# Differential attention: VectorE turns query tiles 1 and 3 of an item instead of 0 and 2, and PV is cut 1, 3, 1, 3

### Which function is being tuned?

```python
# X (2, 1024, 128), Wq and Wk (16, 128, 128), Wv (16, 128, 64), Wo (1024, 128)
Q = jnp.einsum('bse,hec->bhsc', X, Wq) + bq[None, :, None, :]
K = jnp.einsum('bse,hec->bhsc', X, Wk) + bk[None, :, None, :]
V = jnp.einsum('bse,hed->bhsd', X, Wv) + bv[None, :, None, :]
Q1, Q2 = (Q[..., :d], Q[..., d:])
K1, K2 = (K[..., :d], K[..., d:])
A1 = jnp.einsum('bhqd,bhkd->bhqk', Q1, K1) * s
A2 = jnp.einsum('bhqd,bhkd->bhqk', Q2, K2) * s
P = jax.nn.softmax(A1, axis=-1) - lam * jax.nn.softmax(A2, axis=-1)
O = jnp.einsum('bhqk,bhkd->bhqd', P, V)
Y = jnp.transpose(O, (0, 2, 1, 3)).reshape(B, S, -1) @ Wo + bo
```

### Which lines change?

VectorE turns tiles 1 and 3, in steps 4 and 6; TensorE (with ScalarE's evictions) turns tiles 0 and 2, in steps 3 and 5, beside tiles 4 to 7 as before. PV's eight pieces are cut over steps 3, 4, 5, 6 as 1, 3, 1, 3 where they were 3, 1, 3, 1, so that each step has either a turn and one piece or three pieces. The counters of the blocks' trip through DRAM are rewritten for any number of tiles, with two semaphores by parity of the tile's running number, and the sums' transfer `spread_r` is issued ahead of the first store of blocks.

```diff
@@ -332,7 +332,7 @@
         block = ctx.enter_context(nc.Block())
         last0 = 2 * H0
 
-        BY_DVE = (0, 2)
+        BY_DVE = (1, 3)
         BY_PE = tuple(i for i in range(8) if i not in BY_DVE)
 
         def turned(n, s):
@@ -459,24 +459,26 @@
 
             def store_blocks(n, i):
 
-                sp.wait_ge(s_bt_ok, 2 * n + i + 1)
-                if n >= 1:
-                    sp.wait_ge(s_ptr_dma[(n - 1) % 2], 64 * ((n - 1) // 2 + 1))
+                c = len(BY_DVE) * n + i
+                sp.wait_ge(s_bt_ok, c + 1)
+                if c >= 2:
+                    sp.wait_ge(s_ptr_dma[c % 2], 32 * (c // 2))
                 for j in range(4):
-                    sp.dma_start(ptd[i].rearrange("(m p) (b c) -> p m b c", m=4, b=4)[:, :, j, :],
-                                 stage[i][32 * j:32 * j + 32, :].rearrange("p (m c) -> p m c", m=4)).then_inc(s_ptw_dma, 16)
+                    sp.dma_start(ptd[c % 2].rearrange("(m p) (b c) -> p m b c", m=4, b=4)[:, :, j, :],
+                                 stage[c % 2][32 * j:32 * j + 32, :].rearrange("p (m c) -> p m c", m=4)).then_inc(s_ptw_dma, 16)
 
             def load_turned(n, i):
 
-                sp.wait_ge(s_ptw_dma, 64 * (2 * n + i + 1))
+                c = len(BY_DVE) * n + i
+                sp.wait_ge(s_ptw_dma, 64 * (c + 1))
                 if n >= 2:
                     sp.wait_ge(s_pv_mm, n - 1)
                 elif n == 1:
                     sp.wait_ge(s_wprep_ev, 6)
                 at = 4 * BY_DVE[i]
                 for k in range(2):
-                    sp.dma_start(PT[2 * n % 3][k][:, at:at + 4, :, :], ptd[i].rearrange(
-                        "p (b k c q) -> p b k c q", b=4, k=2, c=4)[:, :, k, :, :]).then_inc(s_ptr_dma[n % 2], 16)
+                    sp.dma_start(PT[2 * n % 3][k][:, at:at + 4, :, :], ptd[c % 2].rearrange(
+                        "p (b k c q) -> p b k c q", b=4, k=2, c=4)[:, :, k, :, :]).then_inc(s_ptr_dma[c % 2], 16)
 
             def swap_q(m):
 
@@ -512,11 +514,10 @@
                     sp.dma_start(bv_b[:, :], a["L0_attn_bv"].rearrange("h (o d) -> o (h d)", o=1).to_broadcast([128, H0 * D0])).then_inc(s_ld_l0, 16)
                     load_rest()
                 if own:
-                    store_blocks(n, 0)
                     spread_r(n, 0)
-                    load_turned(n, 0)
-                    store_blocks(n, 1)
-                    load_turned(n, 1)
+                    for i in range(len(BY_DVE)):
+                        store_blocks(n, i)
+                        load_turned(n, i)
 
 
             sp.wait_ge(s_wprep_ev, 3)
@@ -825,7 +826,7 @@
                 if p == 0:
                     prev, tile = (n, s - 4) if s >= 4 else (n - 1, s + 4)
                     if tile in BY_DVE:
-                        act.wait_ge(s_bt_ok, 2 * prev + BY_DVE.index(tile) + 1)
+                        at_least(act, s_bt_ok, len(BY_DVE) * prev + BY_DVE.index(tile) + 1 if prev >= 0 else 0)
                     else:
                         at_least(act, s_tr_mm, turned(prev, tile) + 2)
                 A.activation((E1, E2)[p][s % 4], PS[:, bank:bank + 2, :].rearrange("p a b -> p (a b)"), ACT.Exp,
@@ -836,7 +837,7 @@
 
                 half = s // 4
                 act.wait_ge(s_tr_mm, turned(n, s) + i + 1)
-                if s in (1, 4) and i == 0:
+                if s in (0, 4) and i == 0:
                     at_least(act, s_pv_mm, n - 1 + half)
                 at = s % 4 * 4
                 A.activation(PT[(2 * n + half) % 3][i][:, at:at + 4, :, :].rearrange("p b k q -> p k b q"),
@@ -1180,12 +1181,13 @@
 
             def turn_blocks(n, i):
 
+                c = len(BY_DVE) * n + i
                 dve.wait_ge(s_sub_ok, 8 * n + BY_DVE[i] + 1)
-                if n == 0:
+                if c < 2:
                     dve.wait_ge(s_xt_mm, 4)
                 else:
-                    dve.wait_ge(s_ptw_dma, 64 * (2 * n + i - 1))
-                V.transpose(stage[i].rearrange("p (m k q) -> p k m q", m=4, k=8),
+                    dve.wait_ge(s_ptw_dma, 64 * (c - 1))
+                V.transpose(stage[c % 2].rearrange("p (m k q) -> p k m q", m=4, k=8),
                             E1[BY_DVE[i]].rearrange("p (k m q) -> p k m q", m=4, k=8)).then_inc(s_bt_ok, 1)
 
             def keep_v(v):
@@ -1233,8 +1235,8 @@
                         add_out(n - 2)
                     if s == 2 and nxt and own:
                         low_q(n + 1)
-                    if own and s in (3, 5):
-                        turn_blocks(n, s // 2 - 1)
+                    if own and s - 3 in BY_DVE:
+                        turn_blocks(n, BY_DVE.index(s - 3))
                     if (n, s) == (1, 5):
                         weights_of_rows()
                     if (n, s) == (3, 2):
@@ -1575,7 +1577,9 @@
                 if j == 0:
                     pe.wait_ge(s_v_ev, 4 * (n // 4) + 2 * b + 2)
                 if j == 0:
-                    pe.wait_ge(s_ptr_dma[n % 2], 64 * (n // 2 + 1))
+                    c = len(BY_DVE) * n + len(BY_DVE) - 1
+                    for i in range(2):
+                        pe.wait_ge(s_ptr_dma[i], 32 * ((c - i) // 2 + 1))
                 if j % 4 == 0:
                     pe.wait_ge(s_tr_ev, turned(n, 7) + j // 4 + 1)
                 vt = v_slot(h // 2, b, j // 4)[:, j % 4, 64 * (h % 2):64 * (h % 2) + 64]
@@ -1655,7 +1659,7 @@
             def tok(v, i):
                 return v[:, i * 128:i * 128 + 128]
 
-            PIECES = {3: (0, 1, 2), 4: (3,), 5: (4, 5, 6), 6: (7,)}
+            PIECES = {3: (0,), 4: (1, 2, 3), 5: (4,), 6: (5, 6, 7)}
             for n in range(-1, last0 + 1):
                 prv, own, nxt = n >= 1, 0 <= n < last0, n + 1 < last0
                 for s in range(8):
```

### What did one profiled run look like?

The page is one execution under the profiler, slowest core; times in us unless marked ns, Lnnn a source line. Parts: engine busy times, 40 slices in busy tenths (PEclk is TensorE's granted clock), DMA queues, the critical chain, the costliest instruction groups (busy, mean ns, idle before and its releaser), DMA issues.

```text
span 1615.2 us, 27425 instructions
## 1 busy us (share of the span) xinstructions
PE 1473.3 (91%) x9967; PEld 590.8 (37%) x9967; DVE 1380.3 (85%) x2107; ACT 1203.0 (74%) x1911; POOL 973.6 (60%) x655
## 2 busy tenths in 40 slices
PE   5899999999999999999999999986676999999985
PEld 2333433343334333443334333334531222222224
DVE  6788988998899989998999889888778999999846
ACT  4777888888888888888888888864343888888871
POOL 2789988888888888888888888870022001111101
PEclk9999999999999999999999999988787999999996
DMA  4333333343234323332343333320000110000001
GB/s 123 81 91 92 104 82 81 101 109 86 76 100 109 91 76 103 104 94 77 98 108 89 81 93 106 92 66 1 1 21 20 35 32 12 16 15 15 16 15 33
DMA packets 155504, 110.77 MB, mean 69 GB/s; under 512 B 32246, under 2 KB 143771, under 8 KB 155371
## 3 DMA queue, kind: packets, MB, share of 16 engines
q1 hardware_dynamic: 155370, 109.03, 25.7%
HBM read 53.82 MB, written 34.87 MB: 55 GB/s over the span
## 4 chain that ended last, share of the span: by engine, by line
PE 63%; DVE 13%; issue 11%; ACT 8%; POOL 4%; DMA 1%; SPq 1%; POOLq 0%; DVEq 0%; ACTq 0%
PE PS L1557 18%; PE PS L1569 13%; PE PS L1583 9%; PE PS L1944 4%; PE PS L1626 4%; PE PS L1607 4%; ACT ering L831 3%; DVE nmx L1136 3%; DVE region L1156 2%; PE PS L1907 2%; PE PS L1928 2%; ACT region L855 2%; PE PS L1643 2%; DVE mxp L1463 2%; PE PS L1597 2%
## 5 line engine op out<-in xcount | busy, mean ns | idle before, releaser
L1136 DVE TENSOR_REDUCE nmx<-PS 128x1 f32<-128x1024 f32 x512 | 620.1, 1216 | 76.5 <-PE PS L1558 75.6
L831 ACT ACTIVATE ering<-PS,nmx 128x1024 f32<-128x1024 f32 x512 | 571.4, 1118 | 112.0 <-DVE nmx L1136 110.9
L643 POOL TENSOR_TENSOR ering<-ering 128x1024 f32<-128x1024 f32 x256 | 604.0, 2359 | 21.4
L1557 PE MATMUL PS<-region 64*128 64x512 f16 x1536 | 403.8, 380 | 24.7 <-ACT ering L831 19.3
L1558 PE MATMUL PS<-region 64*128 64x512 f16 x1536 | 403.9, 380 | 0.0
L641 POOL TENSOR_SCALAR ering<-ering,rho 128x1024 f32<-128x1024 f32 x256 | 286.6, 1119 | 152.2 <-DVE rho L1145 151.3
L1463 DVE TENSOR_REDUCE mxp<-PS 128x2 f32<-128x1024 f32 x256 | 304.0, 1220 | 41.2 <-PE PS L1928 37.5
L1043 ACT ACTIVATE ering<-PS 128x1024 f32<-128x1024 f32 x256 | 260.7, 1026 | 75.2 <-PE PS L1907 67.4
L1569 PE MATMUL PS<-ident,ering 128*128 128x128 f32 x1536 | 253.2, 288 | 8.8 <-ACT t L842 5.1
L1569 PEld LDWEIGHTS PS<-ident,ering 128*128 128x128 f32 x1536 | 162.8, 142 | 194.5 <-issue 105.1
L1557 PEld LDWEIGHTS PS<-region 64*128 64x128 f16 x1536 | 112.4, 94 | 297.4 <-ACT ering L831 131.8
(11 more groups left out here) (290 smaller groups left out, 1831.7 us busy)
## 6 DMA issues: line engine op xcount, KB each, us to landing
ptd<-t SPq DMA_DIRECT2D x256, 128.0 KB, 2.4
region<-region SPq DMA_DIRECT2D x64, 256.0 KB, 3.6
t<-ptd SPq DMA_DIRECT2D x44, 256.0 KB, 3.5
region<-ptd SPq DMA_DIRECT2D x44, 256.0 KB, 3.5
va<-ptd SPq DMA_DIRECT2D x20, 256.0 KB, 3.4
acc<-ptd SPq DMA_DIRECT2D x20, 256.0 KB, 3.6
osb<-scr SPq DMA_DIRECT2D x32, 128.0 KB, 3.3
rcp<-scr SPq DMA_DIRECT2D x32, 128.0 KB, 3.2
```

The source lines that it names most:

```text
L643: P.tensor_tensor(e1, e1, e2, ALU.subtract).then_inc(s_sub_ok, 1)
L831: A.activation((E1, E2)[p][s % 4], PS[:, bank:bank + 2, :].rearrange("p a b -> p (a b)"), ACT.Exp, bias=nmx[:, 2 * s + p:2 * s + p + 1], s ...
L1136: V.tensor_reduce(nmx[:, 2 * s + p:2 * s + p + 1], PS[:, bank:bank + 2, :].rearrange("p a b -> p (a b)"), AX.X, ALU.max, negate=True).then ...
L1557: MM(PS[:, bank, :], top[0:64, ql, q], KT[b][0:64, p, kl, :], start=(j == 0), stop=(j == 2))
```

### What were the times without the change?

| | |
|---|---|
| median of 3 runs | 1616.31 us (1613.55 to 1618.24) |
| the profiled execution, its own time | 1616.98 us |
| its span in the trace | 1615.2 us |
| busy: TensorE matmul, VectorE, ScalarE, GpSimd | 1473.3, 1380.3, 1203.0, 973.6 us |
| granted TensorE clock, mean | 0.963 |
| chain that ended last | PE 63%, DVE 13%, issue 11%, ACT 8%, POOL 4% |
| query projection of two items that follow one another, start in the trace | 599.87 and 632.40 us |

### Did it help?

Slower: a run takes 0.61% more time than it did.

The changed kernel takes 1625.35 us (median of 4, 1623.89 to 1626.29) beside 1614.93 us for the kernel before on the same chips (1613.46 to 1618.24). The ratio is 1.0061, 95% interval 1.0041 to 1.0081: slower by 0.6%, 10.4 us. The profiled execution took 1626.29 us, its span is 1624.5 us, the mean granted clock 0.963 as before.

The account below looks back on a forecast made before the run. TensorE was taken as the bound, except at step 3's query chain. 0.54 us lost less 0.19 us regained gave net 0.35 us an item, times 31 about 11 us: 1616.3 + 11 = 1627 us, range 1612 to 1640.

Parts of the forecast that it names:

- 0.54 us less is done beneath the chain: Step 3's chain: TensorE's filling falls from 2.73 to 2.19 us, so 0.54 us must follow in steps 4 to 6.
- 0.19 us comes back in step 5: Step 5's second score tile: its exponential comes about 0.5 us sooner, so a wait of about 0.19 us matmul time goes.
- VectorE's second turn just before step 7: Before step 7, where score banks are scarcer: if it delays exponentials, each item loses some 0.3 us more, 1637 us.
- times 31 items: Whole kernel: the net loss of 0.35 us an item counted for 31 items, about 11 us.
- The strongest way to a faster kernel: Even alternation of turns and PV: exponential waits shrink 0.5 us an item, filling loses nothing, 1601 us; faster given 0.17.

### Why the prediction held, and where its steps did not

The prediction was 1627 us (1612 to 1640), slower by 11 us: 0.35 us an item over 31 items. Measured were 1625.35 us, slower by 10.4 us (ratio 1.0061, 1.0041 to 1.0081). Direction and main cause agree. That the sum came out within 1 us is luck: it left out one term and took another for uniform, and the two errors, 5.4 us and 4.9 us, stood against each other.

**Main cause, shown.** TensorE has 0.54 us less to do in each item while a chain over ScalarE and VectorE keeps it from its next score tiles. An item is one head on one sequence, in eight steps of two score tiles each; PV, the product with V, comes in eight pieces, and a half turn is TensorE's transposing of half a tile. In step 3 of each item the second score tile waits for its banks while the next query is evicted by ScalarE and VectorE, and step 4's second score tile then waits for a maximum and an exponential. From VectorE's low half of the query to that tile it is 3.71 us before and after the change. TensorE can only fill this stretch. Before, three PV pieces lay in it (2.73 us). Now one piece and two half turns do (1.01 + 2 x 0.59 = 2.19 us), so TensorE stands 0.59 + 0.21 us there, where it stood 0.50 us, and has 0.54 us more to do behind it. Two runs bear this out. With VectorE's turns put back and only the PV cut kept, TensorE had two pieces less beneath the chain and an item took 34.38 us instead of 32.53 us (1666.6 us). With one PV piece of the changed kernel moved from step 4 into step 3 (2, 2, 1, 3 pieces), the stretch was still 3.71 us, an item took 32.29 us instead of 33.06 us and the kernel 1603.5 us, faster than before the change (ratio 0.9921, 0.9902 to 0.9939). With tiles and pieces both as before and only the new counters and transfer order kept, it took 1615.34 us (ratio 0.9999, 0.9986 to 1.0012).

**The step "0.54 us less is done beneath the chain": right.** From the start of step 4's second score tile to that of step 5's first, TensorE now takes 3.48 us (611.97 to 615.45) where it took 2.93 us (608.32 to 611.25), 0.55 us more. An item grew from 32.53 to 33.06 us, by 0.53 us.

**The step "0.19 us comes back in step 5": right, and cancelled by the term in the next paragraph.** VectorE's turn no longer stands ahead of a maximum there. The exponential that step 5's second tile awaited starts 5.12 us after the low half of the query (613.38 - 608.26) where it was 6.22 us (610.83 - 604.61). That is 1.1 us sooner and not the 0.5 us of the forecast; the wait is gone, 1.59 to 1.40 us for the two score tiles.

**The step left out of the sum: VectorE's second turn just before step 7.** The prediction named it as something that might cost 0.3 us an item. It does cost, 0.18 us: normalisation and first maximum of step 7 come later, and the output projection waits for the exponential in whose banks it writes (0.91 to 1.09 us in the chain). With only this turn moved one step ahead an item took 32.88 us, 0.18 us less. So 0.54 - 0.19 + 0.18 = 0.53 us an item, where the sum had 0.35 us; over 30 items the term is 5.4 us.

**The step "times 31 items": wrong in what it took for uniform.** Between the low halves of the query made in items 0 and 30 lie 30 distances; at 0.53 us they would be 15.9 us. The traces show 989.55 us before and 1000.57 us after, 11.0 us more. The missing 4.9 us came back in the first four distances. The first rose from 38.71 to 39.55 us. The second fell from 36.93 to 33.58 us, and two VectorE comparisons in it, which no longer run under a GpSimd subtraction, became 2.35 us shorter (2.96 to 0.61 us). The fourth fell from 35.60 to 34.71 us, which was not traced to its cause. How much of the second distance the comparisons account for is argued and not shown: the first distances also differ where the steady ones agree, with 38.71 us in the kernel before and 40.17 us in the one with tiles and pieces as before and only the counters new, both 32.53 us from the fifth on. In the run with VectorE's turn of tile 3 a step earlier, where the comparisons took 2.73 us, the second distance was 35.80 us but the first only 36.74 us. From the last low half to the end the changed kernel takes 1.3 us less (587.7 to 586.4 us); the change does not touch most of that part, and in the four other kernels it was 584.2 to 588.6 us, so nothing is to be read from it.

**The strongest way to a faster kernel** was that an even alternation lets the waits for exponentials shrink by 0.5 us an item with nothing lost in the filling. The wait of step 4's second tile did shrink (TensorE's idle time before it went from 0.50 to 0.21 us), but only because a half turn now lies between it and the tile of step 3, before which TensorE stands a new 0.59 us. Together they rose from 0.50 to 0.80 us: the filling had lost what the waits gained, and more.

The Trainium skill, Perfetto Trace Analysis, section "Optimization Strategies", says to keep the matmul engine as busy as possible, and where it idles, to optimise the engines that block it. This case agrees with the first half: with TensorE idle for 0.61, 0.92 and 0.18 us of an item, in the kernel before, the changed one and the one with a piece moved into step 3, an item took 32.53, 33.06 and 32.29 us. As to the second, no blocking instruction was made faster here: an item fell by 0.77 us by one PV piece placed beneath a chain that stayed as long.

### What carries over to other kernels?

Where TensorE is busy for 98% of a stretch, look for the chain over the other engines that it only just covers, and count what of its work lies beneath, in microseconds: in this kernel even shares by step were worth less than the longest filling at the one step where a chain over the other engines holds TensorE back. Measure by the distance between two equal instructions in successive items, which here repeats to 0.01 us and shows 0.18 us that the total time blurs. Treat the first items apart: here the first four distances gave back 4.9 us of the 15.9 us that the steady loss would have made.

### What did the runs show of the hardware?

Two VectorE comparisons of 128x256 float32 elements with SBUF operands took 0.61 and 0.62 us together in the two kernels that have no VectorE turn in step 5, and 2.96, 2.99, 2.73 and 1.95 us in the four that have one. In the two of these whose GpSimd rows are shown above, its tensor-tensor subtraction of 2.36 and 2.35 us began 0.44 and 0.22 us after them and ended at 91.21 and 89.06 us, just before they did (91.37 and 89.22 us): read so, VectorE's second comparison stood until the subtraction was through. In the kernel with 1.95 us (PV cut as in the changed kernel, tiles as before the change) the subtraction began 0.84 us ahead of the pair, at 89.52 us, and ended 0.42 us before the pair did, at 91.89 us. The Trainium skill, GPSIMD Engine Reference, section "Specifications", says that GpSimd shares its SBUF interfaces with VectorE, and that they contend when VectorE's instruction runs in a two-port mode or has two SBUF inputs. The trace agrees in the effect, the pair being 2.35 us longer; which mode the comparison ran in no run here shows. VectorE's block transposes, SBUF to SBUF too, kept their time beside the same subtraction: in the kernel before, one that started at 608.45 us took 1.23 us while a subtraction ran from 608.71 us.
